# Order of the first loads, bf16 transposes of the dense rows and a later clearing of one block in a recommendation tower

## Chip, cores and metric

The kernel runs on one core of one Trainium2 chip. The metric is the device time of one execution in microseconds (us); the time before is the median of three runs, 263.16 us (262.48 to 264.62).

## What is computed

Each of 1024 samples looks up one row of 32 numbers in each of 26 tables. Two interaction layers with weights W1 (128x26x26) and W2 (128x128x26) and biases b1, b2 follow, are summed over the 32 numbers, and are joined with 16 dense numbers to the input of three small matrix layers.

```
x1 = einsum('bik,bjk,hij->bhk', e, e, W1) + b1       # e: (1024, 26, 32)
x2 = einsum('bik,bjk,hij->bhk', x1, e, W2) + b2
z = concat([x1, x2], axis=1).sum(-1)                  # (1024, 256)
h = concat([z, dense_ctx], axis=1)                    # (1024, 272)
h = relu(h @ W_top1 + b_top1)                         # 512
h = relu(h @ W_top2 + b_top2)                         # 256
y = h @ W_top3                                        # 1
```

All inputs and the output are float32.

## The kernel before

The samples are worked on in eight tiles of 128. Before the first tile comes a head that turns W1 and W2 into the weights of a cubic form, and it is this head that the change touches.

Five queues run side by side and meet at semaphores. **SP** issues the loads in the written order: ids, W1 (`w1_raw`), W2 (`w2_raw`), the two biases, the 16 rows of W_top1 that belong to the dense numbers (`w_dense`), then seven pieces of the small tables (`parts`). **GpSimd** builds the identity matrix and then issues 160 gathers of table rows, 20 for each tile. **TensorE** runs warm-up matmuls (`warm_up`, L627; each call is a float32 matmul of two passes), transposes the ids (L640), a second warm-up, spreads the ids over partitions (L649), multiplies `w_repeat` by `w_dense` (L656, waits for `w_dense_in`), transposes the dense rows (L662, 16 transposes in four PSUM banks, waits for `dense_parts`), a third warm-up, transposes W2 (L671, 26 of them in seven banks, waits for `w2_in`), transposes W1's sums (L675 to L677, waits for `gw_ready`), and then forms `cin` with the products of L682. From there on come the picked rows (L705), the cubic weights (L734 to L746), and the tiles: moments (L720), sums (L754), the three layers. A fourth warm-up (L804) stands between the first tile's sums and the second tile's moments.

PSUM goes through a ring of four banks. TensorE may fill bank n once `drained` has reached n - 3, and ScalarE empties the banks in order with one activation each (`drain`, L826). L682 does not start before all seven banks of W2 are emptied (L678). ScalarE's order in the head is: clear block 2 (`zero_blocks(2)`), the drains of the ids, the copy of L656's product (L842), four drains of the dense rows, `zero_blocks(3)` (L832, one activation over 128x1792), the seven drains of W2, the two of L851 and L852, the twelve drains of `cin`, and then the cubic weights.

**VectorE** makes the parts of the dense rows (`dense_rows_parts`, L377: each number is cut into three pieces of bf16 precision, which are stored as float32 in `cin`), clears a block, waits for W1 and then for both biases (L426, L427), forms the sums of W1 (L428 to L441), `bias_z` and the transposable copies `gw_rows`, and goes on to `one_hot(0)` (L529), some clearing, the splitting of the tables (L511, waits for `raw_in`), the folds of `cin` (each waits for drains of `cin`) and the first tile's transposes and products. Block 3, which `zero_blocks(3)` clears, is wanted by `ones(1)` on VectorE (L498), after the first tile.

The calls of warm-up are counted by `WARM_UP = (8, 2, 2, 10)`.

Of the kernel before, what the change touches and what calls it, by code (L numbers as in the profile page):

```python
# [7 lines left out]
BF16 = mybir.dt.bfloat16  # L8
# [5 lines left out]
def build_tower(nc, dense, ids, tables, w_top1, b_top1, w_top2, b_top2, w_top3, w1, b1, w2, b2, out, gram_rows):  # L14
    B, DC = dense.shape
# [77 lines left out]
    with ExitStack() as ctx:  # L93
# [88 lines left out]
        def view(base, off, *dims):  # L182
            return bass.AP(base.tensor, base.offset + off, [list(base.ap[0])] + [list(d) for d in dims])

        HIGH = 1

        def upper_half(words, *dims):

            return view(words.bitcast(BF16), HIGH, *[[2 * step, n] for step, n in dims])
# [82 lines left out]
        N_FOLD, N_FOLD_T, N_FOLD_CROSS = 35, 16, 17  # L272
        WARM_UP = (8, 2, 2, 10)
        N_HOT = CH + MORE
# [28 lines left out]
        def _(sp):  # L303
            sp.dma_start(ids_all[:], ids.rearrange("(t p) f -> p t f", p=P)).then_inc(ids_in, 16)
            sp.dma_start(w1_raw, w1.rearrange("h i j -> h (i j)")).then_inc(w1_in, 16)
            sp.dma_start(w2_raw, w2.rearrange("h i l -> h (i l)")).then_inc(w2_in, 16)
            sp.dma_start(bias_in[:, 0:1], b1.rearrange("(h a) -> h a", a=1)).then_inc(b_in, 16)
            sp.dma_start(bias_in[:, 1:2], b2.rearrange("(h a) -> h a", a=1)).then_inc(b_in, 16)
            sp.dma_start(w_dense, w_top1[2 * P:2 * P + DC, :]).then_inc(w_dense_in, 16)
            for x, f in enumerate(PICKED):  # L310
# [59 lines left out]
        def _(dve):  # L370
# [3 lines left out]
            def copy(dst, src, signal):  # L374
                nc.vector.tensor_copy(dst, src).then_inc(signal, 1)

            def dense_rows_parts():  # L377

                words = dense_rows[:].rearrange("p t c -> p (t c)")
                left = [dense_rest[:, i * P:i * P + TILES * DC] for i in range(2)]  # L380
                at = T0 * RW + R1
                dve.wait_ge(dense_in, 16)
                nc.vector.memset(view(cin, at + 9 * DC, [RW, TILES], [1, DC]), 0.0).then_inc(dense_parts, 1)
                nc.vector.tensor_tensor(left[0], words, upper_half(words, (1, TILES * DC)),
                                        ALU.subtract).then_inc(dense_parts, 1)
                copy(view(cin, at, [RW, TILES], [3 * DC, 3], [1, DC]),
                     upper_half(words, (DC, TILES), (0, 3), (1, DC)), dense_parts)
                dve.wait_ge(dense_parts, 2)
                nc.vector.tensor_tensor(left[1], left[0], upper_half(left[0], (1, TILES * DC)),
                                        ALU.subtract).then_inc(dense_parts, 1)  # L390
                copy(view(cin, at + DC, [RW, TILES], [3 * DC, 3], [1, DC]),
                     upper_half(left[0], (DC, TILES), (0, 3), (1, DC)), dense_parts)
                dve.wait_ge(dense_parts, 4)
                copy(view(cin, at + 2 * DC, [RW, TILES], [3 * DC, 3], [1, DC]),
                     view(left[1], 0, [DC, TILES], [0, 3], [1, DC]), dense_parts)
# [30 lines left out]
            dve.wait_ge(w1_in, 16)  # L426
            dve.wait_ge(b_in, 32)  # L427
            for groups, n, f0, at in ((2, GA, 0, R_AA), (1, GT, T0, R_TT)):  # L428
                own, step = [GA * (NF + 1), groups], [n_pairs(n), groups]
                copy(view(w1_sym, at, step, [1, n]), view(w1_raw, f0 * (NF + 1), own, [NF + 1, n]), w1_ready)  # L430
                for d in range(1, n // 2 + 1):
                    for i, m, wrap in rotations(n, d):
# [3 lines left out]
                            view(w1_raw, b * NF + a, own, [NF + 1, m]), w1_ready)  # L436
            copy(view(w1_sym, R_ONE, [1, 1]), bias_in[:, 0:1], w1_ready)
            add(view(w1_sym, X_T, [GT, T0], [1, GT]), view(w1_raw, T0, [NF, T0], [1, GT]),
                view(w1_raw, T0 * NF, [1, T0], [NF, GT]), w1_ready)
            add(view(w1_sym, X_AU, [GA, GA], [1, GA]), view(w1_raw, GA, [NF, GA], [1, GA]),  # L440
                view(w1_raw, GA * NF, [1, GA], [NF, GA]), w1_ready)  # L441
            nc.vector.tensor_scalar(bias_z[:], bias_in[:, 1:2], float(K), None, ALU.mult).then_inc(bias_ready, 1)
            dve.wait_ge(w1_ready, N_W1)
# [182 lines left out]
        def _(pe):  # L626
# [31 lines left out]
            for n in range(4):  # L658
                bank = ring_bank(F_DENSE + n)
                for i in range(4):  # L660
                    c, k = n // 2, n % 2 * 4 + i
                    mm = nc.tensor.transpose(bank[0:DR, i * P:(i + 1) * P],  # L662
                                             view(cin, (T0 + k) * RW + R1 + c * DR, [1, DR]), ident[:])
                mm.then_inc(ring_full, 1)
# [156 lines left out]
        def _(act):  # L821
            act.dma_start(dense_rows[:], dense.rearrange("(t p) c -> p t c", p=P)).then_inc(dense_in, 16)

            def drain(n, dst, rows, cols):
                act.wait_ge(ring_full, n + 1)
                nc.scalar.activation(dst, ring[n % 4][0:rows, 0:cols], ACT.Copy).then_inc(drained, 1)  # L826
# [16 lines left out]
            for n in range(4):  # L843
                drain(F_DENSE + n, dense_t[:, n // 2, n % 2 * 4 * P:(n % 2 + 1) * 4 * P], DR, 4 * P)
            zero_blocks(3)
            for n in range(F_W2T, F_GW):
# [7 lines left out]
            for n, (f0, fields, cols) in enumerate(CIN):  # L854
                drain(F_CIN + n, view(cin, f0 * RW + R1, [RW, fields], [1, cols]), P, fields * cols)

            def diagonals_au(k, h):
# [127 lines left out]
```

## Time and profile before

| what | value |
| --- | --- |
| time, median of 3 runs | 263.16 us (262.48 to 264.62) |
| the profiled execution: its time | 264.25 us |
| the profiled execution: its span | 262.4 us |
| mean granted TensorE clock of it | 0.986 |
| busy: TensorE matmul, VectorE, ScalarE, GpSimd | 97%, 77%, 67%, 61% of the span |

The span runs from the first to the last instruction; 1.85 us of the execution's time lie outside it. Busy shares are means over a head with many hand-overs and eight tiles that are much alike. The chain of waits follows the last instruction back to the first, each step to what released it. PE is TensorE's matmuls, PEld its weight loads, DVE is VectorE, ACT ScalarE, POOL GpSimd. The granted clock is a share of TensorE's 2.4 GHz, so that 0.50 is 1.2 GHz; a level is shown only from the first record of it in the trace on.

### The profile page before, as it was taken

To read this page: it belongs to the slowest core of one execution; us is meant where nothing else is said; L and a number is where in the kernel's file an instruction comes from. 1 tells how busy PE (TensorE), PEld (TensorE's weight loads), DVE (VectorE), ACT (ScalarE), POOL (GpSimd) and SP (SyncE) were. 2 spreads that over 40 slices of the span, in tenths; PEclk is the share of its full clock that TensorE was granted. 3 is DMA by queue.
4 is the path that set the end of the run, shared out by engine and by line. 5 is a ranking of instruction groups with operands and counts; after the bars stand their busy time and mean duration, and the time that the engine had idled before them with its cause. 6 is when DMAs were issued, how large, how long until landed. Compare 5 with 4: busy or idle time off the path is not lost.

```text
span 262.4 us, 6389 instructions
## 1 busy us (share of the span) xinstructions
PE 255.4 (97%) x2622; PEld 248.0 (95%) x2622; DVE 201.6 (77%) x406; ACT 175.6 (67%) x403; POOL 159.3 (61%) x168
## 2 busy tenths in 40 slices
PE   7798999999999999999999999999999999999996
PEld 7488999999999999999999999999999999999995
DVE  6588799998999999949993999399939993950000
ACT  4387527989676866776677667766777677766513
POOL 4778887777777777777777777777777710000000
PEclk9679999999999999999999999999999999999999
DMA  7660000002600240014002500240024001000000
GB/s 229 184 164 16 8 13 15 17 11 48 149 13 15 50 63 13 15 38 77 15 13 38 74 16 16 38 73 13 16 41 73 15 5 23 4 3 0 16 12 0
DMA packets 18171, 10.77 MB, mean 41 GB/s; under 512 B 6678, under 2 KB 17616, under 8 KB 18016
## 3 DMA queue, kind: packets, MB, share of 16 engines
q1 hardware_dynamic: 11984, 7.69, 11.0%
q0 software_dynamic: 5120, 2.63, 8.3%
q8 instruction: 20, 0.33, 0.5%
q10 hardware_dynamic: 1040, 0.07, 0.3%
q14 instruction: 7, 0.06, 0.1%
HBM read 9.69 MB, written 0.68 MB: 40 GB/s over the span
## 4 chain that ended last, share of the span: by engine, by line
PE 89%; ACT 6%; DMA 3%; SPq 1%; issue 1%
PE ring L720 35%; PE z_bank L754 21%; PE h_bank L783 6%; PE hot_p L705 5%; PE ring L682 3%; PE ring L771 3%; DMA acts<-in_W_top_dram 3%; PE ring L773 3%; ACT block_e L861 2%; PE h_bank L792 2%; PE ring L746 2%; PE ring L768 1%; PE ring L662 1%; PE h_bank L705 1%; ACT early L826 1%; PE ring L734 1%
## 5 line engine op out<-in xcount | busy, mean ns | idle before, releaser
L364 POOL DMA_INDIRECT rows_e<-in_tbl_dram,ids_all x160 | 158.5, 991 | 50.9 <-issue 48.1
L720 PEld LDWEIGHTS ring<-block_e,pairs 128*80 128x80 f32 (+1 forms) x1024 | 95.8, 172 | 1.7 <-issue 1.3
L720 PE MATMUL ring<-block_e,pairs 128*80 128x44 f32 (+1 forms) x1024 | 96.8, 260 | 0.2 <-ACT early L878 0.2
L552 DVE TENSOR_TENSOR pairs<-emb_p,emb_t 128x512 f32<-128x512 f32 (+1 forms) x48 | 63.1, 1343 | 0.3
L754 PE MATMUL z_bank<-early,cubic_w 128*128 128x128 f32 x496 | 57.1, 276 | 0.0
L754 PEld LDWEIGHTS z_bank<-early,cubic_w 128*128 128x128 f32 x496 | 56.0, 192 | 0.0
L878 ACT ACTIVATE early<-ring 128x432 f32<-128x432 f32 x64 | 33.7, 530 | 16.3 <-PE ring L720 15.3
L861 ACT ACTIVATE block_e<-emb_t 32x256 f32<-32x256 f32 x64 | 41.9, 654 | 1.4
L529 DVE TENSOR_SCALAR cin<-cin,row_f 125x768 bf16<-125x768 f32 (+1 forms) x60 | 32.1, 618 | 0.2
L884 ACT ACTIVATE early<-ring 64x160 f32<-64x160 f32 x64 | 19.0, 296 | 17.9 <-PE ring L720 17.5
L552 DVE TENSOR_TENSOR pairs<-hot_p,emb_t 128x800 f32<-128x800 f32 (+1 forms) x32 | 28.0, 920 | 0.3
L536 DVE TENSOR_REDUCE rows_e<-hot_p 128x64 f32<-128x192 f32 (+1 forms) x16 | 5.8, 403 | 19.9 <-PE h_bank L705 19.9
L868 ACT ACTIVATE block_e<-emb_t 32x160 f32<-32x160 f32 x32 | 15.4, 481 | 1.5 <-DVE emb_t L543 0.8
L783 PE MATMUL h_bank<-acts,wt 128*128 128x128 f32 x128 | 16.2, 280 | 0.0
L543 DVE STREAM_TRANSPOSE emb_t<-rows_e 128x256 f32<-128x256 f32 (+3 forms) x48 | 15.4, 345 | 1.0
L894 ACT ACTIVATE z_sb<-z_bank,bias_z 128x128 f32<-128x128 f32 x8 | 2.9, 367 | 18.4 <-PE z_bank L758 18.4
L783 PEld LDWEIGHTS h_bank<-acts,wt 128*128 128x128 f32 x128 | 15.0, 192 | 0.0
L771 PE MATMUL ring<-z_sb,wt 128*128 128x128 f32 x64 | 14.0, 301 | 0.0
L888 ACT ACTIVATE early<-ring 16x320 f32<-16x320 f32 x32 | 13.7, 428 | 0.4
L705 PE MATMUL hot_p<-parts,cin 125*128 125x96 bf16 x280 | 13.3, 204 | 0.0
L705 PEld LDWEIGHTS hot_p<-parts,cin 125*128 125x128 bf16 x280 | 12.9, 97 | 0.1
L901 ACT ACTIVATE acts<-ring,bias 128x128 f32<-128x128 f32 x32 | 10.6, 366 | 3.1 <-PE ring L773 2.9
(110 smaller groups left out, 283.0 us busy)
## 6 DMA issues: line engine op xcount, KB each, us to landing
rows_e<-in_tbl_dram,ids_all POOLq DMA_INDIRECT x160, 2.3
cin<-gram_rows SPq DMA_DIRECT2D x6, 375.0 KB
cubic_w<-in_L_rec_W_dram SPq DMA_DIRECT2D x1, 1664.0 KB, 7.4
wt<-in_W_top_dram SPq DMA_DIRECT2D x2, 512.0 KB, 3.8
parts<-in_tbl_dram SPq DMA_DIRECT2D x6, 125.0 KB
gram_rows<-early SPq DMA_DIRECT2D x8, 80.0 KB
gram<-gram_rows SPq DMA_DIRECT2D x8, 56.0 KB
early<-in_L_rec_W_dram SPq DMA_DIRECT2D x1, 338.0 KB, 3.6
```

The costliest lines, as they stand in the source:

```text
L364: nc.gpsimd.indirect_dma_start(out=rows_e[:, k % 2, f * K:(f + 1) * K], out_offset=None, in_=tables[f], in_offset=bass.IndirectOffsetOnAxi ...
L529: nc.vector.tensor_scalar(dst[:, at:at + n * P], src[:, (j * NX + x) * P:(j * NX + x + n) * P], row_f[:, c:c + 1], None, ALU.is_equal).the ...
L543: nc.vector.transpose(dst, rows_e[:, k % 2, f * K:(f + n) * K]).then_inc(emb_ready, 1)
L552: nc.vector.tensor_tensor(dst, in0, in1, ALU.mult).then_inc(pairs_ready, 1)
L705: mm = nc.tensor.matmul(picked_at(x), hot[:, at:at + P], view(upper, chunk_at(x, c) * K * 2 + BIG, [N_CHUNKS * K * 2, PARTS], [2, K]), sta ...
L720: mm = nc.tensor.matmul(bank[0:rows, to:to + Q * cols], pairs[:, u, b, r0:r0 + rows], view(block_flat[u], b * Q * QS + f0, [QS, Q], [1, co ...
L754: mm = nc.tensor.matmul(z2_bank[:, 0:P], cubic_w[:, c, :], rhs, start=(c == 0), stop=(c == NV - 1))
L771: nc.tensor.matmul(bank[:, 0:P], wt1[:, 1, cols], z_sb[:, 1, :], start=False, stop=False)
L783: mm = nc.tensor.matmul(h2_bank[:, m * P:(m + 1) * P], wt2[:, c, m * P:(m + 1) * P], h1_sb[:, c, :], start=(c == 0), stop=(c == C1 - 1))
L861: nc.scalar.activation(view(block_flat[k % 2 * 2 + h][lanes], q * QS + 1, [Q * QS, UB], [GA, 2], [1, GA]), view(emb[lanes], h * UB, [1, UB ...
L878: nc.scalar.activation(view(m1, at, to, [P, L1], blocks), view(bank[:], 0, [L1, Q], [1, L1], [Q * L1, nb]), ACT.Copy).then_inc(drained, 1)
L884: nc.scalar.activation(view(m2[odd * N_AU:(odd + 1) * N_AU], at, to, [P, NC2], blocks), view(bank[low], odd, [L2, Q], [2, NC2], [Q * L2, n ...
```

## The change

- `w_dense` is loaded second, behind the ids and ahead of W1 and W2, and no longer behind the biases.
- VectorE waits for the biases after the sums of W1 and no longer ahead of them; the copy of b1 into the sums moves behind that wait.
- The parts of the dense rows are stored as bf16 in `cin`'s memory, and their 16 transposes become bf16 matmuls against the upper halves of the float32 identity.
- `zero_blocks(3)` moves on ScalarE from ahead of W2's drains to behind the drains of `cin`.
- Two more calls of warm-up each in the second and the fourth place.

```diff
+        cin_halves = cin.bitcast(BF16)
-        WARM_UP = (8, 2, 2, 10)
+        WARM_UP = (8, 4, 2, 12)
             sp.dma_start(ids_all[:], ids.rearrange("(t p) f -> p t f", p=P)).then_inc(ids_in, 16)
+            sp.dma_start(w_dense, w_top1[2 * P:2 * P + DC, :]).then_inc(w_dense_in, 16)
             sp.dma_start(w1_raw, w1.rearrange("h i j -> h (i j)")).then_inc(w1_in, 16)
             sp.dma_start(w2_raw, w2.rearrange("h i l -> h (i l)")).then_inc(w2_in, 16)
             sp.dma_start(bias_in[:, 0:1], b1.rearrange("(h a) -> h a", a=1)).then_inc(b_in, 16)
             sp.dma_start(bias_in[:, 1:2], b2.rearrange("(h a) -> h a", a=1)).then_inc(b_in, 16)
-            sp.dma_start(w_dense, w_top1[2 * P:2 * P + DC, :]).then_inc(w_dense_in, 16)
...
-                at = T0 * RW + R1
+                at, step = (T0 * RW + R1) * 2, RW * 2
-                nc.vector.memset(view(cin, at + 9 * DC, [RW, TILES], [1, DC]), 0.0).then_inc(dense_parts, 1)
+                nc.vector.memset(view(cin_halves, at + 9 * DC, [step, TILES], [1, DC]), 0.0).then_inc(dense_parts, 1)
-                copy(view(cin, at, [RW, TILES], [3 * DC, 3], [1, DC]),
+                copy(view(cin_halves, at, [step, TILES], [3 * DC, 3], [1, DC]),
                      upper_half(words, (DC, TILES), (0, 3), (1, DC)), dense_parts)
...
             dve.wait_ge(w1_in, 16)
-            dve.wait_ge(b_in, 32)
...
-            copy(view(w1_sym, R_ONE, [1, 1]), bias_in[:, 0:1], w1_ready)
             add(view(w1_sym, X_T, [GT, T0], [1, GT]), view(w1_raw, T0, [NF, T0], [1, GT]),
                 view(w1_raw, T0 * NF, [1, T0], [NF, GT]), w1_ready)
...
+            dve.wait_ge(b_in, 32)
+            copy(view(w1_sym, R_ONE, [1, 1]), bias_in[:, 0:1], w1_ready)
...
-                    mm = nc.tensor.transpose(bank[0:DR, i * P:(i + 1) * P],
-                                             view(cin, (T0 + k) * RW + R1 + c * DR, [1, DR]), ident[:])
+                    mm = nc.tensor.matmul(bank[0:DR, i * P:(i + 1) * P],
+                                          view(cin_halves, ((T0 + k) * RW + R1) * 2 + c * DR, [1, DR]),
+                                          upper_half(ident[:], (1, P)), start=True, stop=True)
...
-            zero_blocks(3)
             for n in range(F_W2T, F_GW):
...
             for n, (f0, fields, cols) in enumerate(CIN):
                 drain(F_CIN + n, view(cin, f0 * RW + R1, [RW, fields], [1, cols]), P, fields * cols)
+            zero_blocks(3)
```

## Rows read from the trace of the kernel before

**Rows 1.** The page's share of the span by engine in the chain of waits.
```profile
PE 89%; ACT 6%; DMA 3%; SPq 1%; issue 1%
```

**Rows 2.** The chain of waits in order of time: start us, us, what.
```profile
3.27 7.25 DMA acts<-in_W_top_dram
10.56 1.99 PE h_bank L656 x2
12.55 3.56 PE ring L662 x16
16.72 1.59 ACT block_e L832
...
21.53 9.04 PE ring L682 x52
30.57 1.74 PE hot_p L705 x40
```

**Rows 3.** Timeline of TensorE's weight loads: start us, us, engine, line, tiles, count, idle before.
```profile
1.52 3.49 PEld L630 LDWEIGHTS z_bank<-ident 128*128 128x128 f32 x16 [1.52 <-POOL ident L352]
...
6.04 2.69 PEld L649 LDWEIGHTS ring<-ids_t,ident 48*125 48x125 f32 x24
...
16.27 1.93 PEld L671 LDWEIGHTS ring<-ident,cubic_w 128*128 128x128 f32 x16
...
21.53 8.80 PEld L682 LDWEIGHTS ring<-pairs,early 128*128 128x128 f32 x52 [0.87 <-ACT early L826]
```

**Rows 4.** Stretches: busy us and count by engine, granted clock, DMA share, GB/s.
```profile
8.90:9.40 0.50, 0.02 (x1) 0.00 (x0) 0.00 (x0) 0.44 (x1) 0.20 (x2) 0.71 0.64 37
...
12.50:15.70 3.20, 3.20 (x17) 2.85 (x17) 3.20 (x10) 2.18 (x4) 2.29 (x4) 0.50 0.69 224
15.70:16.20 0.50, 0.50 (x5) 0.50 (x4) 0.50 (x2) 0.26 (x2) 0.50 (x1) 0.76 1.07 176
```

**Rows 5.** Timeline of ScalarE in the head.
```profile
12.59 0.59 ACT L842 ACTIVATE wt<-h_bank 80x512 f32<-80x512 f32 x1 [3.04 <-PE h_bank L656]
...
18.21 3.27 ACT L826 ACTIVATE early<-ring 128x512 f32<-128x512 f32 x7
...
34.63 0.60 ACT L826 ACTIVATE cubic_w<-ring 128x512 f32<-128x512 f32 x1 [3.53 <-PE ring L746]
```

**Rows 6.** Timeline of VectorE in the head.
```profile
10.43 0.17 DVE L375 COPY pairs<-early 128x16 f32<-128x16 f32 x1 [2.65 <-DMA bias_in<-in_L_rec_b_dram]
...
13.22 5.27 DVE L529 TENSOR_SCALAR pairs<-pairs,row_f 125x768 bf16<-125x768 f32 x10
...
20.89 1.79 DVE L511 TENSOR_TENSOR parts<-parts 125x1600 f32<-125x1600 f32 x1
...
25.44 0.22 DVE L375 COPY cin<-cin 128x64 f32<-128x64 f32 x1 [0.89 <-ACT cin L826]
...
28.47 0.31 DVE L375 COPY cin<-cin 128x160 f32<-128x160 f32 x1 [1.95 <-ACT cin L826]
```

**Rows 7.** DMA issues: tile, queue, count, KB, median us from issue to landing.
```profile
cubic_w<-in_L_rec_W_dram SPq DMA_DIRECT2D x1, 1664.0 KB, 7.4
...
early<-in_L_rec_W_dram SPq DMA_DIRECT2D x1, 338.0 KB, 3.6
```

**Rows 8.** Timelines of TensorE, VectorE and GpSimd around tile 1; landing times of the gathers.
```profile
71.37 6.00 PE L720 MATMUL ring<-block_e,pairs 128*128 128x108 f32 x64
...
60.38 0.77 DVE L543 STREAM_TRANSPOSE emb_t<-rows_e 128x256 f32<-128x256 f32 x2
...
68.64 1.75 DVE L552 TENSOR_TENSOR pairs<-hot_p,emb_t 128x800 f32<-128x800 f32 x2
...
29.47 3.11 POOL L364 DMA_INDIRECT rows_e<-in_tbl_dram,ids_all  x1 [0.30 <-issue]
...
53.62 0.94 POOL L364 DMA_INDIRECT rows_e<-in_tbl_dram,ids_all  x1 [0.30 <-issue]
...
DMA to landing us min/median/max: 2.3/2.3/4.5
```

More of the change, by code:

```diff
@@ L390, in dense_rows_parts @@
                                         ALU.subtract).then_inc(dense_parts, 1)
-                copy(view(cin, at + DC, [RW, TILES], [3 * DC, 3], [1, DC]),
+                copy(view(cin_halves, at + DC, [step, TILES], [3 * DC, 3], [1, DC]),
                      upper_half(left[0], (DC, TILES), (0, 3), (1, DC)), dense_parts)
                 dve.wait_ge(dense_parts, 4)
-                copy(view(cin, at + 2 * DC, [RW, TILES], [3 * DC, 3], [1, DC]),
+                copy(view(cin_halves, at + 2 * DC, [step, TILES], [3 * DC, 3], [1, DC]),
                      view(left[1], 0, [DC, TILES], [0, 3], [1, DC]), dense_parts)
```

## Prediction

> **What bounds the kernel now.** I read the chain of waits first. TensorE holds 89% of it [rows 1], and from L682 on, at 21.53 us, it is TensorE almost without a break to the end. Ahead of L682 it is not: the chain goes through the landing of `w_dense`, through TensorE at low speed, and through ScalarE [rows 2]. So the question for each edit is by how much it lets L682 start earlier, and whether the stages behind can follow. I then read TensorE's timeline and the granted clock of the head, ScalarE's and VectorE's timelines for what hides or delays an edit, and last the hand-over to tile 1, where the three engines and the gathers come closest.
>
> The clock first. The first 16 warm-up passes take 3.49 us, 218 ns each; the 24 passes of L649, of as many columns, take 2.69 us, 112 ns each [rows 3]. That is 1.2 and then 2.4 GHz, and the level changed near 6 us. After L649 TensorE is idle, waiting for `w_dense`; the granted clock falls in the stretch from 8.90 to 9.40, is 0.50 from 12.50 to 15.70 and is back in the stretch from 15.70 to 16.20 [rows 4]. L656 and all of L662 run in the low stretch.
>
> **The change, part by part.**
>
> *Second warm-up, two calls more.* Four passes: 0.45 us at L649's 112 ns, 0.87 us at 218 ns [rows 3]. I take 0.45, as L649 directly behind runs at the fast pace. L649's last load ends at 6.04 + 2.69 = 8.73 us, so L656 could be taken up at 8.73 + 0.45 = 9.2 us, against 10.56 now.
>
> *`w_dense` second in SP's queue.* It is issued now at 3.27 and lands 7.25 us later, at 10.52 [rows 2]. Issued in W1's present place, ahead of all large loads, I bound its trip by W1's 3.6 us from below and by W2's 7.4 us from above [rows 7]; it takes over a slot about 2.0 us ahead of its own, so it lands between about 4.9 and 8.7 us. Both are ahead of 9.2, and the 1.64 us that TensorE idles for it are gone. W1 and W2 each go one issue later, about 0.6 us. W1 is not wanted before VectorE reaches it at 10.43 - 2.65 = 7.78 us [rows 6]; W2 is wanted at about 11.5 us (below), some 2 us after its present landing. The issues behind them, the tables', stand where they stood, since the sum of the issues ahead is the same; GpSimd's queue has nothing moved.
>
> *L656 at full speed.* L682's 52 passes cover 10,368 columns in 8.80 us, 0.85 ns a column [rows 3]. L656's two passes of 512 columns are then 0.87 us at 2.4 GHz and 1.74 at 1.2. Now 2.03 us lie between its start and ScalarE's copy L842 (10.56 to 12.59) [rows 2, 5], so 0.29 is latency. With the clock high, L842 starts at 9.2 + 0.87 + 0.29 = 10.36 us.
>
> *The bf16 transposes.* No transpose of this form is in the trace. Nearest are L705's bf16 passes of 96 columns, 1.74 us for 40, so 43 ns each and 58 ns for 128 columns [rows 2]; from above the W2 transposes in float32 at 1.93 us for 16, 121 ns [rows 3]. Now they take 3.56 us for 16, 222 ns each. A bank of four takes 0.23 to 0.48 us, and ScalarE's drain of a bank about 0.48: ScalarE sets the pace at either bound, so this price is not in the sum while the clock is high. VectorE's copies change only their output type; they lie some 4 us ahead of the first transpose, so a gain is worth nothing and a loss of a few tenths nothing either.
>
> *ScalarE's chain without `zero_blocks(3)`.* From L842 on the activations can follow each other: one copy, four dense drains, seven W2 drains. The seven take 3.27 us [rows 5]; at the same pace the first five take 5 x 0.48 = 2.40. So the last W2 bank is empty at 10.36 + 5.67 = 16.03 us, and L682, which starts 0.05 us after that drain now, starts at 16.08 instead of 21.53: **5.45 us earlier**. W2's 26 transposes at 121 ns keep ahead of drains at 0.48 a bank of four. The 1.59 us of clearing [rows 2] go behind `cin`'s drains, where ScalarE has 3.53 us without work before the first cubic drain [rows 5]; without that cover it would cost its 1.59 again.
>
> *The late bias wait.* VectorE no longer idles 2.65 us; the sums of W1 run from 7.78 us on, and the wait for the biases stands behind them. The biases arrive at 10.43 as now, or 0.6 later. Behind that wait stand two tiny operations and three copies, about 0.7 us, then `one_hot(0)`: it starts between 11.1 and 11.7 us instead of 13.22 [rows 6], 2.1 to 1.5 us earlier. Behind it VectorE has 0.89 and 1.95 us of idle time at the folds, both for `cin`'s drains, which come 5.45 us earlier [rows 6]. VectorE can thus follow by 2.1 + 0.89 + 1.95 = 4.9 us, or 4.3 with late biases; I take 4.4. It trails TensorE's 5.45 by about 1.1 us.
>
> *Does the rest follow?* The closest hand-over is the moments of tile 1, at 71.37 us on TensorE; VectorE's last product for them ends at 68.64 + 1.75 = 70.39, 0.98 us ahead [rows 8]. *The fourth warm-up* stands just there, with four passes more: 0.45 us. So TensorE arrives 5.45 - 0.45 = 5.0 us earlier, VectorE needs 5.0 - 0.98 = 4.0 and has 4.4. The gathers do not move with the head. Tile 1's last gather of the first fields starts at 53.62 and lands 2.3 us later, at 55.9; VectorE's transposes, now at 60.38, would come at 56.0 [rows 8]. It just fits.
>
> **The sum.** 5.45 - 0.45 = 5.0 us off the profiled execution's own 264.25 us: 259.3 us. That execution lies 1.1 us above the median shown, 263.16; if that difference lies outside the head, the median after is 258.2.
>
> **The rivals.**
>
> *The clock falls again.* It fell with barely 0.2 us of idle time behind L649, whose matmuls fill 48 rows, and L656 fills only 16; idleness alone may not be the cause. What speaks against: the gap is closed and four full passes are added. If it is low from 9.1 to 15.9 as now: L842 at 9.2 + 2.03 = 11.23, bf16 transposes 16 x 0.116 from 11.1 to 13.0, warm-up 4 x 0.218 to 13.85, nine W2 transposes at 0.222 to 15.9, seventeen at 0.121 to 18.0, the last bank emptied 0.6 later: L682 at 18.6, 2.9 us earlier, 2.5 in all: 261.7 us. If it rises earlier, the time lies between; at about 12.5 it is 260.3.
>
> *Slower: the low clock reaches L682.* The clock came back behind 3.56 us of slow, dense transposes in float32; in their place stands about half as much TensorE work, and W2's transposes are paced by drains. Were all 26 at 0.222 us, they would end at 13.85 + 5.8 = 19.6 and L682 start at 20.3, 1.2 us early; a low stretch of 6.8 us (9.1 to 15.9 now) over L682 costs 3.4. Net 1.2 - 3.4 - 0.45 = -2.65: 266.9 us. It decides once the low stretch reaches 1.5 us into L682 (then nothing is left), and by over 1% of the median from 4.6 us. Against it: the W2 transposes ran at clock 1.00 with gaps between them.
>
> The Trainium skill, page "TensorE: Matmul & The Clock Gate", Part 4 (PE-mode transpose), says that a transpose does not count as TensorE's being busy for raising the clock. The rows disagree so far: the clock rose behind sixteen transposes and few other passes [rows 4]. By that rule the W2 transposes would not hold it, which is this rival with its 266.9 us.
>
> *VectorE trails further.* The split waits for the tables, whose landing no view states; they are there by 20.89 us [rows 6]. If no earlier, VectorE follows by 0.89 + 1.95 = 2.8 us only, and tile 1's moments wait 4.0 - 2.8 = 1.2 us: 260.5.
>
> *The gathers become the bound.* Some of them take 3.11 us instead of 0.94 beside VectorE's folds, and a landing takes up to 4.5 us instead of 2.3 [rows 8]. Either adds 2.2 us to the 55.9; tile 1's moments would wait about 1.8 us: 261.0.
>
> The Trainium skill's page "SBUF — State Buffer", section Who interferes with whom, says that VectorE in some modes locks GpSimd out of a shared port for a whole instruction; the stretched gather agrees. By that rule the moved VectorE work stretches other gathers than now, and no row says which.
>
> **How the numbers follow.** High clock and all follows: 0.53, 259.3 us. Clock low for a while: 0.29, of which 0.12 below 260.5. VectorE trails: 0.07. Gathers: 0.06. Slower: 0.05. A measurement of this kernel can tell about 1% from no change, that is 260.5 and 265.8 us. Faster by over 1%: 0.53 + 0.12 + 0.05 of VectorE's = 0.70; within 1%: 0.25; slower: 0.05. The range goes from the median's 258.2, a little lower for the transposes' and warm-ups' bounds, to the low clock's 261.7: 258.0 to 261.8.
>
> **What would show it.** L656 at about 9.2 us with no wait for a DMA ahead of it; no stretch at 0.50 after 9 us; ScalarE's twelve activations from L842 on at 0.48 us; L682 at 16.1; `zero_blocks(3)` after `cin`'s drains with idle time still behind it; no new wait of TensorE before 71.37 - 5.0 = 66.4 us. The prediction is wrong if the clock is 0.50 between 9 and 16 us, or if TensorE waits for VectorE at L720.

## The result and the profile after

The median of 20 runs after is 262.65 us (260.74 to 265.45), of 20 runs of the kernel before beside them 264.31 (262.48 to 265.44): a ratio of 0.9939, 95% interval 0.9914 to 0.9964. Ratios and intervals, here and below, leave out runs more than 1.5% above the quickest of their kernel: three of these 20, and at most three of any other kernel's. The gain is 1.7 us. The forecast was 259.3 in a range from 258.0 to 261.8, so the time lies above the range.

| | before | after |
| --- | --- | --- |
| time of the profiled execution | 264.25 us | 261.96 us |
| its span | 262.4 us | 259.9 us |
| mean granted clock | 0.986 | 0.993 |

The profiled execution gained 2.3 us of the 5.0 forecast. The page's chain of waits has lost its DMA share [rows 1]:

```profile
PE 93%; ACT 5%; issue 1%; POOL 0%; POOLq 0%
```

The head answers to [rows 3] in TensorE's timeline of the kernel after (start us, us, engine, line, tiles, count, idle before). L651, L658, L664, L674 and L685 are L649, L656, L662, L671 and L682 of before.

```profile
5.31 1.91 PE L632 MATMUL z_bank<-ident 128*128 128x128 f32 x8
7.15 3.16 PE L651 MATMUL ring<-ids_t,ident 48*125 48x128 f32 x24
10.24 1.11 PE L658 MATMUL h_bank<-acts 16*80 16x512 f32 x2
11.28 1.93 PE L664 MATMUL ring<-ident,cin 128*80 128x128 bf16 x16
...
13.96 3.45 PE L674 MATMUL ring<-ident,cubic_w 128*128 128x128 f32 x26
...
18.28 9.04 PE L685 MATMUL ring<-pairs,early 128*128 128x224 f32 x52 [0.55 <-ACT early L829]
```

Between 1.52 us and L685 no row of the view has an idle time in brackets: the wait for `w_dense` is gone. Still L685 starts at 18.28, not 16.08. The stretches of the kernel after (length, busy us of PE, PEld, DVE, ACT and POOL, granted clock, DMA share, GB/s) say why:

```profile
7.80:10.20 2.40, 2.40 (x23) 2.32 (x22) 2.25 (x21) 1.19 (x2) 1.79 (x3) 1.00 0.62 171
10.20:11.10 0.90, 0.90 (x3) 0.21 (x2) 0.17 (x2) 0.60 (x1) 0.75 (x1) 1.00 0.48 119
11.20:14.50 3.30, 3.30 (x24) 3.22 (x24) 3.30 (x9) 2.62 (x5) 2.63 (x3) 0.50 0.49 136
14.60:17.10 2.50, 2.50 (x23) 2.50 (x23) 2.39 (x6) 2.20 (x5) 1.89 (x3) 1.00 0.93 247
```

The clock is 0.50, the 1.2 GHz level, from 11.2 to 14.5 us with TensorE busy through all of 7.8 to 17.1. What ran ahead of the fall are L651's matmuls on 48 rows and L658's on 16. ScalarE's timeline of the kernel after shows the price, and the moved clearing (`zero_blocks(3)`, L835) with its cover:

```profile
11.39 0.59 ACT L845 ACTIVATE wt<-h_bank 80x512 f32<-80x512 f32 x1 [0.44 <-PE h_bank L658]
11.96 2.04 ACT L829 ACTIVATE dense_t<-ring 80x512 bf16<-80x512 f32 x4
14.90 3.32 ACT L829 ACTIVATE early<-ring 128x512 f32<-128x512 f32 x7 [0.90 <-PE ring L674]
...
27.73 1.70 ACT L835 ACTIVATE block_e<-ident 128x1792 f32<-128x1792 f32 x1
31.38 0.60 ACT L829 ACTIVATE cubic_w<-ring 128x512 f32<-128x512 f32 x1 [1.94 <-PE ring L749]
```

VectorE's timeline of the kernel after, answering to [rows 6], shows the late bias wait and `one_hot(0)` behind it:

```profile
10.93 0.15 DVE L377 COPY pairs<-bias_in 128x1 f32<-128x1 f32 x1 [0.88 <-DMA bias_in<-in_L_rec_b_dram]
...
11.63 5.24 DVE L531 TENSOR_SCALAR pairs<-pairs,row_f 125x768 bf16<-125x768 f32 x10
```

The loss from forecast to profile has two terms. L658 started at 10.24 instead of 9.2, since the eight passes of the second warm-up took 1.84 us (7.15 - 5.31) and the clock came up only beside L651: 1.04. From L845 to L685 lie 18.28 - 11.39 = 6.89 us instead of 5.72, of which 0.90 is ScalarE's wait for L674 at the low clock: 1.17. Together 2.2 us: 259.3 + 2.2 = 261.5, and with the 0.2 us by which more lies outside this span (2.06 against 1.85) and 0.3 lost at tile 1 and behind it, 262.0.

That is one execution. Of the 20 after, ten have a mean clock of 0.999 or more: in these it did not fall once it was up (how late it came up is not in this mean). They run from 260.74 to 264.16 us, with a median of 262.3. The fall is not all of it.

### The profile page after: what moved, and what is told of

Its sections match the earlier page's. It is cut to its first block, busy times and chain, and to the rows that moved or that the text cites. A ratio compares the mean times of both kernels' runs of the same rounds, so it can differ in the third digit from the quotient of the medians.

```text
span 259.9 us, 6404 instructions
## 1 busy us (share of the span) xinstructions
PE 255.1 (98%) x2630; PEld 249.0 (96%) x2630; DVE 201.8 (78%) x406; ACT 175.7 (68%) x403; POOL 159.0 (61%) x168
## 4 chain that ended last, share of the span: by engine, by line
PE 93%; ACT 5%; issue 1%; POOL 0%; POOLq 0%
PE ring L723 35%; PE z_bank L757 21%; PE h_bank L786 6%; PE hot_p L708 5%; PE ring L685 3%; PE ring L774 3%; PE ring L776 3%; PE z_bank L632 2%; ACT block_e L864 2%; PE h_bank L795 2%; PE ring L749 2%; PE ring L771 1%; PE h_bank L708 1%; ACT early L829 1%; PE ring L651 1%; PE ring L632 1%
## 5 line engine op out<-in xcount | busy, mean ns | idle before, releaser
L723 PEld LDWEIGHTS ring<-block_e,pairs 128*80 128x80 f32 (+1 forms) x1024 | 95.8, 172 | 1.9 <-issue 1.5
L723 PE MATMUL ring<-block_e,pairs 128*80 128x44 f32 (+1 forms) x1024 | 96.9, 260 | 0.2 <-ACT early L881 0.2
```

The lines of the kernel that those rows point to most:

```text
L723: mm = nc.tensor.matmul(bank[0:rows, to:to + Q * cols], pairs[:, u, b, r0:r0 + rows], view(block_flat[u], b * Q * QS + f0, [QS, Q], [1, co ...
```

## The experiments

### The same kernel again

> The changed kernel once more, unaltered. Theory 1 (the low clock in the head took the missing gain): the profiled execution of the changed kernel lost 2.2 us to stretches at 0.50; in another execution the rise and the fall lie elsewhere against the program, so L685 starts anywhere between 16.1 us (clock high from 6 us on) and 19 us, and the span moves with it; the ratio to the kernel before is again about 0.994. Theory 2 (the gathers set tile 1's moments): L685 may move, but L723 of tile 1 starts no earlier than about 68.5 us, some 10 us after the last gather of tile 1's first fields has landed at about 58.4.

The median of 11 runs is 262.66 us (260.58 to 265.31), the ratio 0.9932 [0.9903, 0.9961]. The profiled execution is one of the two longest, 265.28 us; it is used here for where time is lost, not for how much is lost on the median. TensorE's timeline of it:

```profile
5.13 1.06 PE L632 MATMUL z_bank<-ident 128*128 128x128 f32 x8
6.12 2.88 PE L651 MATMUL ring<-ids_t,ident 48*125 48x128 f32 x24
8.93 1.08 PE L658 MATMUL h_bank<-acts 16*80 16x512 f32 x2
9.94 1.11 PE L664 MATMUL ring<-ident,cin 128*80 128x128 bf16 x16
...
15.81 9.04 PE L685 MATMUL ring<-pairs,early 128*128 128x224 f32 x52 [0.62 <-ACT early L829]
...
69.59 6.58 PE L723 MATMUL ring<-block_e,pairs 128*128 128x108 f32 x48 [3.36 <-DVE pairs L554]
```

Here the clock did not fall in the head, and L685 starts at 15.81: 5.72 us earlier than before, and 0.27 ahead of the forecast 16.08. Yet the span is 262.4 us, that of before. Tile 1's moments (L723) wait 3.36 us and start at 69.59, only 1.78 us earlier than the 71.37 of [rows 8]. VectorE's timeline of this execution shows for what:

```profile
57.49 0.77 DVE L545 STREAM_TRANSPOSE emb_t<-rows_e 128x256 f32<-128x256 f32 x2 [1.68 <-issue]
...
66.50 0.51 DVE L545 STREAM_TRANSPOSE emb_t<-rows_e 128x320 f32<-128x320 f32 x1 [1.97 <-DMA rows_e<-in_tbl_dram,ids_all]
```

The first ends about when the last gather of the first fields, issued at 54.41, can have landed; the second is by name for the last four gathers of the tile. The summary of the gathers in this execution:

```profile
DMA to landing us min/median/max: 2.3/2.4/6.9
```

The last gather of tile 1 starts on GpSimd at 59.53 and lands at about 66.5; it is the one of 6.9 us. What stood beside it is in SP's queue, of this execution first, then of the kernel before:

```profile
58.10 0.43 SPq L340 DMA_DIRECT2D wt<-in_W_top_dram  x1
58.57 0.41 SPq L300 DMA_DIRECT2D cin<-gram_rows  x1
```

```profile
63.83 0.43 SPq L338 DMA_DIRECT2D wt<-in_W_top_dram  x1
64.31 0.41 SPq L298 DMA_DIRECT2D cin<-gram_rows  x1
```

Before, the last gather of the tile was issued at 58.95, some 5 us ahead of the load of W_top2 and the spreading of the ids. The faster head pulled both to 58.10, into the gathers; the gathers themselves did not move.

One execution, and a long one, could be chance. Two other profiles, both of kernels shown further down, have the load of W_top2 issued ahead of tile 1's last gather: with the ids on 128 rows (61.05 and 61.49), and with the split ids and the old warm-up (58.46 and 58.92). In both VectorE's transpose of those rows waits, and starts 5.6 us after the gather's issue:

```profile
67.11 0.51 DVE L547 STREAM_TRANSPOSE emb_t<-rows_e 128x320 f32<-128x320 f32 x1 [0.84 <-DMA rows_e<-in_tbl_dram,ids_all]
```

```profile
64.52 0.51 DVE L553 STREAM_TRANSPOSE emb_t<-rows_e 128x320 f32<-128x320 f32 x1 [0.72 <-DMA rows_e<-in_tbl_dram,ids_all]
```

In the first profile of the kernel after, the load (60.68) comes behind the last gather (59.59), and this transpose has no wait.

The wait in the long execution then cost twice. The stretches of this execution:

```profile
60.00:66.00 6.00, 6.00 (x56) 6.00 (x55) 4.53 (x8) 3.69 (x6) 4.48 (x6) 1.00 0.73 156
66.30:69.50 3.20, 0.00 (x0) 0.00 (x0) 2.96 (x6) 2.35 (x6) 2.31 (x3) 1.00 0.08 15
69.80:73.10 3.30, 3.30 (x18) 3.30 (x18) 3.30 (x4) 0.53 (x1) 2.56 (x3) 0.50 0.10 15
```

Behind 3.2 us without a matmul the clock is 0.50 for 3.3 us, which takes about 1.7 more (half of it): the 1.78 us still ahead at L723 are gone.

### Take away either cause

Fewer gathers (tile 0's last four are left out and GpSimd clears those rows, so it is some 5 us ahead from then on):

```diff
-for f in [*range(T0), *GATHERED_T]:
+for f in [*range(T0), *(GATHERED_T if k else [])]:
```

> The changed kernel without tile 0's four gathers of the last fields: GpSimd clears those rows before the ids arrive, so tile 0's samples get zeros for four fields, and every later gather starts some 5 us earlier. Theory 2 (the gathers set tile 1's moments): VectorE's waits for gathers (5.1 us in all) go, tile 1's moments start up to 1.5 us earlier in executions whose head is fast, median about 1 us below the changed kernel's, ratio 0.990. Theory 1 (the clock alone): nothing moves on the chain, since TensorE is idle 0.2 us there; ratio 0.994.

Median 261.25 us (259.62 to 263.16, 6 runs), ratio 0.9882 [0.9838, 0.9927]. In its profile TensorE waits for VectorE nowhere. The clock still fell in 2 of 6 runs. The profiled one, 262.65 us, is one of them: TensorE is busy throughout, and the clock is 0.50 from 10.4 to 17.2 us, 6.8 us and twice as long as in the kernel after, over more than half of W2's transposes. The 52 passes start at 19.48.

The ids on 128 rows (zeros beside the 48, so that L651's matmuls fill the array's rows; same passes, same columns; the one transpose of the ids, L642, is padded with them):

```diff
+ids_pad = sb("ids_pad", [P, P])        # ids in 48 columns, the rest 0
...
-view(ident[0:NX * TILES, :], x * TILES + k, [0, XP]), ids_t[:],
+view(ident[:], x * TILES + k, [0, XP]), ids_t[:],
```

> The changed kernel with L651's matmuls filling all 128 rows: the 48 rows of the ids and of the identity are padded with zeros to 128, the products are the same and as long. Theory 1, in the form that the clock fell because of what ran and not because TensorE was idle: no stretch at 0.50 behind L651, L658 and L664 at full speed, L685 at 16 to 17 us instead of 18.3, span 1 to 2 us lower unless gathers hold it; ratio 0.988 to 0.991. Rival (the clock falls at some time whatever runs): a stretch at 0.50 behind 9 us as before, ratio 0.994.

Median 261.49 us (260.23 to 263.42, 6 runs), ratio 0.9889 [0.9851, 0.9926]. The mean clock is 0.999 or 1.000 in all six. In the profiled one (263.42, the longest of the six) the stretches of the head stay at 1.00 (these two, and 11.4 to 15.1):

```profile
6.80:9.40 2.60, 2.60 (x25) 2.52 (x24) 2.60 (x20) 1.19 (x2) 2.19 (x2) 1.00 0.91 329
9.50:11.40 1.90, 1.90 (x19) 1.10 (x19) 1.07 (x8) 1.43 (x3) 1.60 (x2) 1.00 0.25 75
```

L687, the L685 of after, starts at 16.31. But its gathers make it wait twice, and the first time at tile 0. GpSimd's, VectorE's and TensorE's timelines of this execution:

```profile
25.34 5.26 POOL L367 DMA_INDIRECT rows_e<-in_tbl_dram,ids_all  x1 [0.30 <-issue]
```

```profile
33.26 0.77 DVE L547 STREAM_TRANSPOSE emb_t<-rows_e 128x256 f32<-128x256 f32 x2 [3.48 <-DMA rows_e<-in_tbl_dram,ids_all]
```

```profile
43.48 4.07 PE L725 MATMUL ring<-block_e,pairs 128*128 128x108 f32 x40 [1.38 <-DVE pairs L556]
...
70.23 6.00 PE L725 MATMUL ring<-block_e,pairs 128*128 128x108 f32 x63 [1.03 <-DVE pairs L556]
```

One gather takes 5.26 us, beside VectorE's folds (additions from 22.7 to 29.8 us); before, the longest took 3.11 [rows 8].

Neither of the two kernels is clear of the changed kernel by itself: both intervals overlap its 0.9914 to 0.9964. The two edits together, below, are.

The extra warm-up taken back:

```diff
-WARM_UP = (8, 4, 2, 12)
+WARM_UP = (8, 2, 2, 10)
```

> The changed kernel with the old numbers of warm-up calls (2 and 10 instead of 4 and 12). If the added calls only cost: L651 0.45 to 0.9 us earlier and tile 1's moments 0.45 us earlier again, so 0.9 to 1.3 us faster than the changed kernel, ratio 0.989 to 0.991. If they hold the clock: stretches at 0.50 get longer by about 3 us and the time grows by 1 to 1.5 us, ratio 0.998. If the gathers hold tile 1's moments: the fourth warm-up's calls only fill a wait, and at most 0.9 us is gained.

Median 263.49 us (259.93 to 267.52, 6 runs). The ratio, 0.9887 [0.9831, 0.9944], is that of its three quickest and says nothing of the rest. None of the six has a mean clock above 0.993, so it fell in all of them, against ten of 20 with the extra warm-up. Six runs don't show it slower; the profiled execution is a quick one, 260.43.

### Take away both, then undo one part at a time

Both edits in one kernel.

> The changed kernel with two things at once: L651's matmuls fill 128 rows (zero padding, same products), and tile 0's four gathers of the last fields are left out (their rows are cleared on GpSimd, so tile 0's samples get zeros for four fields), which brings every later gather some 5 us ahead. Theory (the clock in the head and the gathers at tile 1 together took the missing gain): L685 at 15.8 to 16.5 us, no wait of TensorE before tile 1's moments, which start at 66 to 67 us; about 259.3 us as the prediction's sum had it, ratio 0.980 to 0.984. Rival (a third cause): 261 us or more, ratio 0.988 as with either alone.

Median 260.2 us (259.35 to 261.37, 6 runs), ratio 0.9861 [0.9825, 0.9896], and the mean clock 1.000 in every run. This interval lies below that of the changed kernel; the ratio lies between the two that were expected. The two causes about add: 262.65 - 261.25 = 1.40 for the gathers, 262.65 - 261.49 = 1.16 for the rows, 2.45 for both, each known to no better than about 0.9 us. TensorE's timeline:

```profile
6.29 2.78 PE L659 MATMUL ring<-ids_t,ident 128*125 128x128 f32 x24
9.01 1.08 PE L666 MATMUL h_bank<-acts 16*80 16x512 f32 x2
...
15.87 9.04 PE L693 MATMUL ring<-pairs,early 128*128 128x224 f32 x52 [0.63 <-ACT early L837]
...
66.40 5.79 PE L731 MATMUL ring<-block_e,pairs 128*128 128x108 f32 x60
```

L693 at 15.87 (forecast 16.08) and tile 1's moments at 66.40 without a wait (forecast 66.4); the time is 259.35 us (forecast 259.3). This execution is the quickest of the six; the median is 0.9 us more.

The parts, undone on this base. `zero_blocks(3)` back ahead of W2's drains:

```diff
+            zero_blocks(3)
             for n in range(F_W2T, F_GW):
...
-            zero_blocks(3)
```

> As 'both' (128 rows, four gathers of tile 0 left out and their rows cleared), with zero_blocks(3) back in its old place ahead of W2's drains. If the clearing was fully on the path: 1.6 us slower than 'both'; if W2's transposes and drains have slack: 0 to 0.5 us.

`w_dense` back behind the biases (one line moved):

```diff
-            sp.dma_start(w_dense, ...)     # second
...
+            sp.dma_start(w_dense, ...)     # behind bias_in
```

> As 'both' (128 rows, four gathers of tile 0 left out and their rows cleared), with w_dense loaded behind W1, W2 and the biases again. TensorE waits for it at about 9.2 us until 10.5: 1.3 us slower than 'both' with a high clock; if the wait lets the clock fall again, a stretch at 0.50 follows and it is 2.5 to 4 us.

The dense parts and their transposes back in float32:

```diff
-nc.tensor.matmul(bank[...], view(cin_halves, ...), upper_half(ident[:], (1, P)), ...)
+nc.tensor.transpose(bank[...], view(cin, ...), ident[:])
```

> As 'both' (128 rows, four gathers of tile 0 left out and their rows cleared), with the dense rows' parts and their 16 transposes in float32 again. By the prediction ScalarE's drains set the pace at either form while the clock is high: 0 to 0.3 us slower than 'both'. If the form itself counts: 1 to 2 us slower, since 16 transposes take 1.9 us instead of 0.9 and W2's start behind them.

TensorE's timelines, first of the one with the early clearing, then with the late `w_dense`, then in float32:

```profile
8.70 1.08 PE L666 MATMUL h_bank<-acts 16*80 16x512 f32 x2
...
14.46 1.46 PE L682 MATMUL ring<-ident,cubic_w 128*128 128x128 f32 x10 [1.30 <-ACT early L837]
...
17.15 9.04 PE L693 MATMUL ring<-pairs,early 128*128 128x224 f32 x52 [0.63 <-ACT early L837]
```

```profile
10.59 1.13 PE L666 MATMUL h_bank<-acts 16*80 16x512 f32 x2 [1.90 <-DMA acts<-in_W_top_dram]
...
18.63 9.04 PE L693 MATMUL ring<-pairs,early 128*128 128x224 f32 x52 [0.55 <-ACT early L837]
```

```profile
8.91 1.08 PE L666 MATMUL h_bank<-acts 16*80 16x512 f32 x2
...
16.18 9.04 PE L692 MATMUL ring<-pairs,early 128*128 128x224 f32 x52 [0.54 <-ACT early L836]
```

| undone | L666 to the 52 passes | against 6.86 | median us, 6 runs | against 260.2 |
| --- | --- | --- | --- | --- |
| clearing late | 17.15 - 8.70 = 8.45 | +1.59 | 260.75 | +0.55 |
| `w_dense` second | 18.63 - 10.59 = 8.04, behind a wait of 1.90 | +2.76 at the 52 passes' start | 261.3 | +1.1 |
| bf16 parts | 16.18 - 8.91 = 7.27 | +0.41 | 261.0 | +0.8 |

The clearing costs in the head the 1.59 us of [rows 2]. At the end of the kernel the medians of the first two differ by less than the head does, and all three by less than the intervals can part (0.9849 to 0.9916, 0.9859 to 0.9932 and 0.9843 to 0.9913 against 0.9825 to 0.9896): the head's rows, one execution each, show each price; the times point the same way and show none. For the float32 form they are no measure of the transposes either: in its profile TensorE also waits 1.01 us at tile 0, where VectorE waits 2.34 us for a gather. The late bias wait was not tried by itself.

With the late `w_dense` the clock fell also with 128 rows, behind those 1.90 us without a matmul, but only in three of the six runs (mean clock 0.993, 261.8 to 262.2 us); the three in which it did not took 260.68 to 260.80. By these few runs the wait alone costs about 0.5 us on the median of 260.2, and the fall 1.2 more. The stretches of the profiled one, in which it fell:

```profile
8.70:10.50 1.80, 0.00 (x0) 0.00 (x0) 1.18 (x11) 0.60 (x1) 1.50 (x2) 1.00 0.59 82
11.60:14.80 3.20, 3.20 (x24) 3.15 (x24) 3.20 (x7) 2.62 (x5) 2.29 (x4) 0.50 0.58 148
```

### Are the gathers a bound only after the change?

Two extra gathers at the start of GpSimd's queue, in both kernels, make all others 2.5 us later:

```diff
 pool.wait_ge(ids_in, 16)
+for x in range(2):
+    nc.gpsimd.indirect_dma_start(out=late[:, x, :], ..., ap=ids_all[:, 0, 0:1])
```

> The changed kernel with two more gathers, into a tile of their own, ahead of all others: 2.5 us later on GpSimd, everything else equal. Theory (the gathers of tile 0 and tile 1 bound the changed kernel): tile 0's and tile 1's moments wait for VectorE, and the median grows by 1.5 to 2.5 us, to 264 to 265 us, ratio 1.000 to 1.004. Rival (gathers have slack, the clock alone decides): 262.7 us as without, ratio 0.994.

> The kernel before with the same two gathers ahead of all others, 2.5 us later on GpSimd. Theory: its VectorE comes to tile 1's rows 4.5 us after they have landed and 0.98 us ahead of TensorE, so most of the delay is covered: 0 to 1 us slower, ratio 1.000 to 1.004, and the difference between before and after shrinks to nothing. Rival: the same 2 us slower as the changed kernel if the gathers bind there too.

After: median 263.94 us (13 runs), 1.3 more than without, ratio 1.0003 [0.9977, 1.0029] against 0.9939. Before: 264.16 (12 runs), against 264.18 of the kernel before beside it, ratio 1.0002 [0.9975, 1.003]. The kernel before has these 2.5 us to spare; the one after has not. In the longest of the runs after, the profiled one (268.16 us), VectorE waits 6.02 us for a gather at tile 0, TensorE 4.78, and the granted clock is 0.50 from 46 to 56 us.

### A version that beats both

Two ways to give the gathers room, with all work done and the ids on 128 rows. The ids of tiles 0 and 1 in a load of their own, ahead of the rest (GpSimd waits for the first piece, and for the second ahead of tile 2):

```diff
-sp.dma_start(ids_all[:], ...).then_inc(ids_in, 16)
+sp.dma_start(ids_all[:, 0:2], ids_rows_in[:, 0:2]).then_inc(ids_first_in, 16)
+sp.dma_start(ids_all[:, 2:], ids_rows_in[:, 2:]).then_inc(ids_in, 16)
```

> The changed kernel, whole, with L651's matmuls filling 128 rows, and the ids loaded in two pieces, those of tiles 0 and 1 first, so that GpSimd starts on 26 KB instead of 104 KB. Theory: the first gather starts 0.5 to 1 us earlier than 4.4 us and all behind it, the clock stays high, TensorE's waits before the first moments shrink from 2.4 us to about 1: ratio 0.984 to 0.987, below the changed kernel and the kernel before. Rival (landing times scatter more than that): ratio 0.988 to 0.990, as with 128 rows alone.

> As 'ids2' (the changed kernel, whole, L651 with 128 rows, ids of tiles 0 and 1 first), with the old numbers of warm-up calls, 2 and 10. If the 128 rows alone hold the clock, the added calls only cost: L685's place 0.45 to 0.9 us earlier, and 0 to 0.9 us faster than 'ids2', ratio 0.983 to 0.987. If the added calls are still needed: executions with stretches at 0.50 appear, the spread grows, and the ratio is 0.988 or more. If the gathers hold tile 1's moments: the same as 'ids2', 0.987.

And SP waiting for tile 1's last gathers ahead of W_top2's load, alone and with the split ids:

```diff
+sp.wait_ge(gathered[1][1], 16 * len(GATHERED_T))   # tile 1's last gathers
 sp.dma_start(wt2, ...)
```

> The changed kernel with 128 rows in L651, and with SP's loads of W_top2 and of tile 2's spread ids issued only after tile 1's last gathers have landed. Theory (these loads, issued 5 us earlier than in the kernel before, sit between the gathers' packets): tile 1's last gather lands about 2.5 us after its issue, at 61 to 63 us, VectorE's second wait for rows goes and TensorE's 1.0 us wait at tile 1 with it; ratio 0.984 to 0.987 against 0.989 with 128 rows alone. Rival (only GpSimd's issue, stretched by the folds, is late): landing and ratio as with 128 rows alone.

> The same wait of SP's on the whole kernel with 128 rows and the ids of tiles 0 and 1 first. Theory: the last wait at tile 1 goes; 259.3 to 260.2 us, ratio 0.982 to 0.986. Rival: as without the wait, 260.5 us, ratio 0.987.

| version, 6 runs | median us | lowest to highest | ratio to before |
| --- | --- | --- | --- |
| split ids | 260.54 | 259.89 to 260.68 | 0.9869 [0.9835, 0.9902] |
| split ids, old warm-up (5 runs) | 260.51 | 259.92 to 260.58 | 0.9868 [0.9847, 0.9889] |
| SP waits | 260.05 | 259.89 to 262.0 | 0.9857 [0.982, 0.9893] |
| SP waits, split ids | 260.25 | 259.69 to 260.9 | 0.9852 [0.9821, 0.9882] |

All four are 1.3 to 1.5% quicker than before and 0.8 to 1% quicker than after, and their intervals lie below that of the kernel after. They cannot be told from each other, from the version with gathers left out (260.2), or from 128 rows alone (0.9889). With the split ids the first gather starts at 3.09 us, not at 4.44. With SP waiting (128 rows, ids in one load), SP's queue shows the load of W_top2 behind tile 1's last gather, which starts at 58.51; TensorE's timeline at tile 1 stands below it:

```profile
61.01 0.39 SPq L342 DMA_DIRECT2D wt<-in_W_top_dram  x1
```

```profile
67.48 6.08 PE L726 MATMUL ring<-block_e,pairs 128*128 128x108 f32 x64 [0.72 <-DVE pairs L557]
```

VectorE no longer waits for the last gathers, and the longest landing of a gather is 4.1 us, against 6.9 above. The expectation that TensorE's wait would go with it was wrong: 0.72 us are left at tile 1, against 1.03 with 128 rows alone. What the collision is worth in time is thus not shown.

In the profiles of the two split-ids versions without SP's wait the 52 passes start at 16.85 with the new warm-up and at 15.14 with the old one, the earliest of all; in the latter TensorE waits 1.5 us at tile 1, and the spans are 258.7 and 258.8 us. Between these two executions the gathers took back what the head had gained.

## Why the prediction was wrong, step by step

**Where it was right.** The wait for `w_dense` is gone in every kernel that loads it second. With the clock high, ScalarE's chain sets the pace: from the copy to the 52 passes 15.87 - 10.12 = 5.75 us in the kernel with both causes away, forecast 5.67 + 0.05. The 16 bf16 transposes take 1.11 us at 1.00, 69 ns each between the bounds of 58 and 121, and 1.93 at 0.50, 121 each against the 116 of the rival. Their value was put at nothing with a high clock; undone, they cost 0.41 us in the head. A bank of four in float32 (1.95 us for 16, so 0.49) takes as long as its drain, which may be why; no run parts it. The clearing is hidden, with 1.94 us of idle time left behind it. `one_hot(0)` starts at 11.63, forecast 11.1 to 11.7. VectorE follows as counted: its products of tile 1's moments start at 64.37 with both causes away, 4.27 us earlier than before, forecast 4.4. The tables were there by 19.28 us, so the rival in which VectorE trails for them is out. With both causes away the sum stands as written, 259.35 against 259.3 us in that execution, the quickest of its six. The lower end of the range rested on a median before of 263.16; that of 20 runs is 264.31, about the profiled execution's 264.25.

**First failed step: "idleness alone may not be the cause", and the chance of 0.53 that the clock stays high.** The forecast rested on the gap being closed. It is closed, and the clock fell. The profiled execution is the rival "the clock falls again" nearly to the number: the 52 passes at 18.28 (18.6 in the rival), 2.5 us of span (2.5), 261.96 us (261.7). Some of that is luck: the fall came 2 us later and was half as long as the rival had it, and the late start of the high clock, which the rival did not have, made up for it. What the runs add is which work it follows. With L651 on 48 rows, the head otherwise as after, 23 of 56 runs (after, again, fewer gathers, old warm-up, later gathers) have a mean clock of 0.999 or more; with 128 rows and no wait for `w_dense` 47 of 47 do, and the matmuls take no longer (2.78 us against 2.88). L658, on 16 rows, was the same in all of them. On one chip, in one set of runs, it is 8 of 23 against 6 of 6. Some of the falls among the 56 come behind waits at a tile, as in the second profile of the kernel after, so 33 is not the number of falls in the head; the stretch in the head without idle time is shown in three profiles (after, fewer gathers, old warm-up).

48 rows do not always bring it: in the other two profiles of the kernel after, again and with later gathers, the second warm-up was quick (1.06 us for eight passes, against 1.87 and 1.91 with fewer gathers and in the kernel after), and the clock did not fall in the head. So the late start of the high clock could be what brings the fall, and not the rows. Against that stands the profile of the split ids, on 128 rows: its second warm-up was as slow as in the kernel after (1.92 against 1.91 us), and the clock did not fall.

```profile
5.31 1.92 PE L640 MATMUL z_bank<-ident 128*128 128x128 f32 x8
```

So the rows are shown to matter; why they do, no run shows.

The term that was mis-sized with it is the second warm-up: 0.45 us where the clock is up, 0.87 where it is not; 0.45 was chosen because L649 ran fast directly behind. In the profiled execution it measured 1.1 us: L651 starts at 7.15, L649 of before at 6.04. The start of the high clock differs from execution to execution, and the row of one execution was taken for all.

The slow rival asked whether W2's transposes would hold the clock. In the kernel after they ran at 1.00 from 14.6 to 17.1 us. With fewer gathers the low stretch ran on over more than half of them, 6.8 us as that rival had it, but it ended 2.3 us ahead of the 52 passes: the clock rose at 17.2 us, when TensorE had run nothing but these transposes since about 14.2. The Trainium skill, page "TensorE: Matmul & The Clock Gate", Part 4 (PE-mode transpose), has them not count as TensorE's being busy; the fall that its rule would give, on into the 52 passes, is in none of the profiles here. Whether these passes run in the mode that the page means, no view states.

**Second failed step: "It just fits".** The gathers were checked against one landing, that of the first fields (55.9), with 0.06 on their becoming the bound. Two things were not looked for. SP's queue behind the faster head: W_top2's load and the ids' spreading are released by work that comes 5.7 us earlier, and they fell on the tile's last gathers, the last of which landed 6.9 us after its issue, against a median of 2.4; three profiles show it, and in those where the load came later it is not there. And the stretched gather: 5.26 us beside the folds in one execution, where before shows 3.11 and 2.58. The mechanism of that rival was right and its price, 1.8 us of waiting, too small for the second profile of the kernel after: 3.36 us, and behind it the low clock for 3.3 us more, so that 5.72 us earlier at L685 became nothing at the end. That is one of the two longest executions of 11; how often it goes so far is not shown. On the median the gathers are worth about 1.4 us.

The Trainium skill's page "SBUF — State Buffer", section Who interferes with whom, speaks of VectorE shutting GpSimd out for a whole instruction. The gather of 5.26 us agrees at most in kind: it lies beside a row of fold instructions, of which the longest takes 1.34 us, so no lock for one of them gives it. No run took the folds away, and in the kernel with both causes away two gathers beside the same folds took 2.37 and 2.57 us, so what makes one of 5.26 stays open.

**In sum.** With neither cause the median is 260.2, 4.0 us below the 264.22 of the kernel before beside it, where 5.0 were forecast; of the 2.45 us below the changed kernel the rows are worth about 1.2, the gathers about 1.4. What is left between 260.2 and the 259.3 forecast was not settled; the six runs go from 259.35 to 261.37, and the other five left no trace in which to look for the difference. The moment at which the clock comes up is a candidate: it differs between the profiles here.

## What to carry to other kernels

A stage that gets quicker releases loads earlier: list what its end triggers in every queue, and lay those transfers beside the ones that did not move. When a gap ahead of a thinly filled matmul is closed, do not count on the high clock: look at how many rows the work ahead of the fall uses, and try filling them with zeros where this costs no pass. Take the clock's start from more than one execution before a term of half a microsecond rests on it.

## What the runs showed of the hardware

- The granted clock fell from 1.00 to 0.50 with TensorE busy without a break since 1.52 us, behind 24 matmuls on 48 rows and two on 16, and stayed there 3.3 us (6.8 with fewer gathers); the same passes on 128 rows went without a fall, by the mean clock, in 47 of 47 runs. A stretch of 3.2 us without a matmul (tile 1) was followed by one at 0.50, and one of 1.90 (`w_dense` late) was in three of six runs.
- The moment at which the clock comes up in the head differs between executions of one kernel: eight passes of the second warm-up took 1.06 us in one and 1.91 in another. In the profiled execution of the kernel before with later gathers it came up only behind the dense transposes: 24 passes took 5.48 us, against 2.88 in the second profile of the kernel after. The mean clock of that execution is 1.000 all the same, so what lies ahead of the first rise isn't counted in it. TensorE's timeline of it:

```profile
6.30 5.48 PE L657 MATMUL ring<-ids_t,ident 48*125 48x128 f32 x24
```

- A gather issued 1.4 us behind a load of 512 KB from SP's queue landed 6.9 us after its issue, against a median of 2.4, with the DMA engines busy to 0.73 on the mean; issued 0.4 to 0.5 us behind that load, in two other profiles, its rows were there after 5.6 us.
- One gather instruction on GpSimd took 5.26 us instead of 0.94 beside a row of VectorE additions (5.25 in the kernel after with later gathers).
